# A six-layer decoder on one core: one order of whole steps for all engines, replaced by an order of its own for each engine

## The chip, the cores and the metric

The kernel runs on one core of one Trainium2 chip, as one program. The time is the device time of one execution in microseconds (us); lower is better.

## The reference, cut to what matters

64 sequences of 64 tokens with 128 features pass through six layers. Each layer adds its result to its input and normalizes every token (no scale, no shift). In the code's numbering the normalizations are 0 to 5.

```python
x = ln(x + causal_attention(x))                    # norm 0: 16 heads of 8, projections with biases
x = ln(x + sum_e gate[:, e] * (relu(x @ A[e]) @ B[e]))   # norm 1: dense, all 8 experts, gates from ctx and tok
x = ln(x + top2_experts(x, hidden 128))            # norm 2: weights are the two largest scores themselves
x = ln(x + running_mean(x))                        # norm 3: a causal mean over the sequence
x = ln(x + cross_attention(x, ctx, ctx))           # norm 4: one head of 128, 64 keys per sequence
x = ln(x + top2_experts(x, hidden 512))            # norm 5: weights are a softmax of the two largest scores
```

## The kernel before, in words

The 4096 tokens are 8 groups (`g`) of 4 tiles of 128 tokens. Everything is float32. For the two top-2 layers (called stage 3 and stage 6 after their place in the code) the groups form three parts `p`: groups 0 to 2, 3 to 5, and 6 and 7. When the last group of a part has been scored (`router`), a step `route` counts the tokens of each expert, gives each token a slot in a buffer in memory that is sorted by expert, and writes the expert of every block of 128 slots. GpSimd (POOL) then scatters the rows with indirect DMAs, two for each tile (L689). The blocks, 31, 31 and 23 of them for the three parts, are loaded four at a time (`rows_in`), turned on TensorE (`rows_turn`), go through `s_up` and `s_down` with the weights of their expert, and are stored again (`rows_out`). In stage 3 a unit of work is four blocks, in stage 6 one. The weights and biases of a block are loaded into small rings by `stage` and `stage_b`. POOL gathers the results back by group (`gather`, L701), and `combine` weighs and adds them on VectorE (DVE).

The work is cut into steps, tuples such as `("s_up", p, st, k)`. A function lists the steps of each of nine **tracks** in order: attention; the dense layer; norm 1 with the scoring and routing of stage 3; the expert blocks of stage 3; two tracks for what follows it (`second`, even and odd groups: gather, combine, running mean, cross attention, scoring for stage 6); routing of stage 6; its expert blocks; and the last combining. The list `TURNS`, written out in the kernel, says how many steps to take from each track in turn and so merges all tracks into **one order of steps**. Five engine programs, TensorE (PE), ScalarE (ACT), VectorE (DVE), GpSimd (POOL) and SyncE (SP, which issues most of the DMAs), each run through this one list and emit their share of every step in which they have one. So each engine works strictly in order, with semaphore waits ahead of what depends on another engine, and any two engines meet any two steps in the same order. A wait holds everything that comes later on that engine.

Details that the prediction uses:
- `light` is four PSUM banks that nearly all small matmuls take in turn. `att_values` keeps its bank until `att_heads` has read it, `ln_turn` of norm 0 until `ln_split` has.
- `blocks` places the loads: the first loads of the rings stand ahead of a part's first `rows_in`, and each later load right after the unit that frees its place. `rows_in` of a part's first quad waits on SP for the scatter (L621).
- After a part's last `rows_out` SP waits until the stores have landed and then raises `stored[p]` (L634), for which `gather` waits.
- `ctx_l` of a group makes SP issue the load of the next group's context (L552), which TensorE's next `ctx_l` needs.
- `s_down` on DVE adds the bias and writes `rows_y`, a ring of two; it first waits until the store of two quads before has landed.
- In `router` of stage 6 DVE computes the gap between the two scores, ACT its exponential (L843), and DVE waits for it and goes on, all within one step.

## Time and profile before

| | |
|---|---|
| median of three runs | 991.52 us (985.9 to 994.04) |
| the profiled execution | 988.55 us |
| its span, first to last instruction | 986.8 us |
| mean granted TensorE clock | 0.89 of 2.4 GHz |
| TensorE busy | 778.7 us, 79% of the span |
| DVE, ACT, POOL busy | 537.5, 477.5, 386.3 us |

The profile is of one execution; its time is 1.75 us over its span and 2.97 us under the median. Busy time of an engine is the union of its instructions. Idle time of an engine is put down to what released it (an instruction of another engine, a DMA, or "issue", where the profile shows no releaser).

### The profile page before, as it was taken

The numbers are of one execution on the slowest core, as the hardware profiler recorded it, in microseconds if no ns is written. First come the engines' busy times: TensorE is split into PE (matmuls) and PEld (weight loads), VectorE is DVE, ScalarE is ACT, GpSimd is POOL, SyncE is SP. The second block draws the span as 40 slices with busy tenths as digits, with TensorE's granted clock in tenths as the row PEclk, the third lists the DMA queues.
The fourth block names the chain that finished last, engine by engine and source line by source line (L and its number), as shares of the span: only waits on it lengthen the run. The fifth ranks groups of instructions, "written<-read, shape, count | busy, mean of one in ns | idle before, by whom it ended". The sixth has DMA issues, their size and how long they took to land.

```text
span 986.8 us, 18417 instructions
## 1 busy us (share of the span) xinstructions
PE 778.7 (79%) x5936; PEld 641.6 (65%) x5936; DVE 537.5 (54%) x2028; ACT 477.5 (48%) x1215; POOL 386.3 (39%) x425
## 2 busy tenths in 40 slices
PE   5779899797997999966699887487977778867840
PEld 2357677676786688843577775366877568857840
DVE  3566866667755577578557668354412436312223
ACT  2535345354344464355455634445645556634631
POOL 5505050140671602187370066724356153244233
PEclk9989989799898999989799978677999978987975
DMA  9600000000123422012232322425687356866741
GB/s 308 191 2 12 2 11 1 12 1 1 27 82 98 106 54 66 22 33 84 63 86 70 93 73 83 163 69 153 193 236 227 86 157 169 227 175 182 203 119 51
DMA packets 135662, 98.45 MB, mean 100 GB/s; under 512 B 24080, under 2 KB 119312, under 8 KB 135312
## 3 DMA queue, kind: packets, MB, share of 16 engines
q1 hardware_dynamic: 126656, 77.58, 28.4%
q0 software_dynamic: 8192, 16.79, 5.5%
q10 hardware_dynamic: 720, 2.90, 0.8%
q8 instruction: 50, 0.82, 0.3%
q14 instruction: 44, 0.36, 0.1%
HBM read 70.03 MB, written 27.20 MB: 99 GB/s over the span
## 4 chain that ended last, share of the span: by engine, by line
PE 48%; POOL 13%; DVE 12%; issue 9%; DMA 7%; ACT 7%; SPq 4%; POOLq 0%; DVEq 0%; ACTq 0%
PE mix L1248 8%; PE hid L1272 6%; PE mix L1293 5%; POOL rows_sorted L689 5%; ACT x_all L802 4%; PE light L1181 4%; POOL rows_back L701 3%; PE hid L1230 3%; PE hid L1231 3%; PE hid L1232 3%; PE light L1201 2%; DMA rows<-rows_sorted 2%; POOL picked L674 2%; DMA staged<-in_w_in 2%; POOL picked L677 2%
## 5 line engine op out<-in xcount | busy, mean ns | idle before, releaser
L701 POOL DMA_INDIRECT rows_back<-rows_done,slot x128 | 122.1, 954 | 181.9 <-ACT x_all L802 77.6
L689 POOL DMA_INDIRECT rows_sorted<-x_all,slot x128 | 127.9, 999 | 101.1 <-DVE slot L1057 63.5
L833 ACT ACTIVATE hidden_s<-hid,staged 128x128 f32<-128x128 f32 x425 | 119.9, 368 | 81.8 <-PE hid L1272 81.5
L1272 PE MATMUL hid<-rowsT,staged 128*128 128x128 f32 x850 | 125.1, 295 | 23.1 <-DMA staged<-in_w_in 13.4
L1272 PEld LDWEIGHTS hid<-rowsT,staged 128*128 128x128 f32 x850 | 113.2, 207 | 33.6 <-ACT rowsT L839 19.8
L1008 DVE TENSOR_TENSOR rows_y<-mix,staged_b 128x128 f32<-128x128 f32 (+2 forms) x107 | 39.3, 370 | 170.5 <-PE mix L1293 156.7
L1248 PEld LDWEIGHTS mix<-late 128*128 128x128 f32 x1024 | 122.2, 192 | 5.0 <-issue 1.3
L1248 PE MATMUL mix<-late 128*128 128x128 f32 x1024 | 124.0, 275 | 0.0
L1293 PE MATMUL mix<-late,hidden_s 128*128 x680 | 97.6, 290 | 4.6 <-ACT hidden_s L833 3.0
L776 ACT ACTIVATE shifted<-shifted 128x512 f32<-128x512 f32 x64 | 40.3, 630 | 119.5 <-DVE shifted L925 119.5
L819 ACT ACTIVATE late<-hid 128x512 f32<-128x512 f32 x128 | 73.0, 594 | 51.9 <-PE hid L1232 49.5
L990 DVE SCALAR_TENSOR_TENSOR z<-mix,gate,z 128x128 f32<-128x128 f32 x224 | 63.0, 344 | 59.5 <-PE mix L1248 58.8
L1293 PEld LDWEIGHTS mix<-late,hidden_s 128*128 128x128 f32 x680 | 89.7, 206 | 6.1 <-issue 5.8
L669 POOL TENSOR_TENSOR idle_pool<-att_pack 128x1 f32<-128x1 f32 x8 | 1.5, 193 | 229.7 <-DVE gate_src L911 229.7
L1181 PE MATMUL light<-k_x,q_m 128*128 128x512 f32 x128 | 70.9, 636 | 7.6 <-issue 4.1
L1230 PE MATMUL hid<-x_lo,w_hi 128*128 128x512 f32 x128 | 64.7, 506 | 8.3 <-issue 5.8
L922 DVE TENSOR_REDUCE row_max<-light 128x8 f32<-128x512 f32 x64 | 44.0, 688 | 37.9 <-PE light L1184 37.8
L802 ACT ACTIVATE x_all<-z,shift,rstd 128x128 f32<-128x128 f32 x128 | 52.3, 483 | 23.8 <-DVE shift L972 23.4
L674 POOL TENSOR_SCALAR picked<-gate_src 128x256 f32<-128x256 f32 x64 | 59.3, 926 | 2.7
L1231 PE MATMUL hid<-x_hi,w_hi 128*128 128x512 f32 x128 | 55.4, 433 | 0.0
L1232 PE MATMUL hid<-x_hi,w_lo 128*128 128x512 f32 x128 | 55.2, 432 | 0.0
L1257 PE MATMUL light<-att_pack,rows 128*128 128x128 f32 x170 | 29.8, 303 | 30.2 <-DMA rows<-rows_sorted 30.2
(144 smaller groups left out, 1394.8 us busy)
## 6 DMA issues: line engine op xcount, KB each, us to landing
staged<-in_w_in SPq DMA_DIRECT2D x85, 258.0 KB
staged_b<-in_b_out SPq DMA_DIRECT2D x170, 64.0 KB, 3.0
rows<-rows_sorted SPq DMA_DIRECT2D x38, 256.0 KB, 3.5
rows_done<-rows_y SPq DMA_DIRECT2D x38, 256.0 KB, 3.0
staged<-in_w_in SPq DMA_DIRECT2D x85, 64.5 KB
rows_sorted<-rows SPq DMA_DIRECT2D x2, 1984.0 KB, 13.0
x_all<-in_x SPq DMA_DIRECT2D x8, 256.0 KB, 6.8
rows_sorted<-x_all,slot POOLq DMA_INDIRECT x128
```

Of the source, the lines that this page charges most:

```text
L674: pool.tensor_scalar(one, gate_src[:, :, 1], float(e), None, ALU.is_equal).then_inc(is_e_done, 1)
L689: pool.indirect_dma_start(out=rows_sorted[p], out_offset=bass.IndirectOffsetOnAxis(slot[p, st][:, i, c:c + 1], 0), in_=x_all[:, PARTS[p][i ...
L701: pool.indirect_dma_start(out=rows_back[n % 2][:, c, i], out_offset=None, in_=rows_done[p], in_offset=bass.IndirectOffsetOnAxis(slot[p, st ...
L802: ins = act.activation(x_all[:, g, i], z_of(g, step[2])[:, i], ACT.Identity, bias=shift[k][:, i:i + 1], scale=rstd[k][:, i:i + 1])
L833: ins = act.activation(hidden_s[st][:, k % 2, j * P:(j + 1) * P], hid[:, n % 2, j * P:(j + 1) * P], ACT.Relu, bias=staged[st][:, r, place[ ...
L1181: pe.matmul(bank, q_m[:, b].rearrange("p a q -> p (a q)"), k_x[:, b // 2 % 2, b % 2].rearrange("p a k -> p (a k)"), start=True, stop=False ...
L1230: pe.matmul(hid[:, n % 2], w_hi[:, e, cols], x_lo[g % 2][:], start=True, stop=False)
L1231: pe.matmul(hid[:, n % 2], w_hi[:, e, cols], x_hi[g % 2][:], start=False, stop=False)
L1232: pe.matmul(hid[:, n % 2], w_lo[:, e, cols], x_hi[g % 2][:], start=False, stop=True).then_inc(hid_full[n % 2], 1)
L1248: ins = pe.matmul(mix[:, m % 2, i * D:(i + 1) * D], hidden[:, k % 2, c, i * P:(i + 1) * P], w_out[2][:, e, c], start=(c == 0), stop=(c == ...
L1272: ins = pe.matmul(hid[:, n % 2, c * P:(c + 1) * P], weights, rowsT[st][:, c if st == 3 else unit % 4], start=True, stop=True)
L1293: ins = pe.matmul(mix[:, m % 2, i * D:(i + 1) * D], hidden_s[st][:, k % 2, (i + c) * P:(i + c + 1) * P], flat[:, bass.ds(e * (CHUNKS[st] * ...
```

## The change

The nine tracks become eleven: the loads `stage` and `stage_b` leave `blocks` and form a track for each stage, in the order unit by unit, `stage` then `stage_b`. The POOL half of `route` becomes steps of its own, `scatter`, one for each group of the part. The exponential and the two shares of stage 6 leave `router` and become a step `shares` with its own buffer for each group (`gap`, `gap_exp`). The table `WORK` says which engines have a share in a kind of step. In place of `TURNS` a string `MERGED` names, sign by sign, a track **and an engine**: the next step of that track in which that engine has a share is the next one in that engine's program. So within a track each engine keeps the order of before, but between tracks each engine has an order of its own. All semaphore counts are taken from the order of the engine that raises them, and the PSUM banks are handed out along the merged string, to the bank given back longest ago. The semaphores `stored` and SP's wait for the landing of a part's last stores go; `gather` waits for these stores on POOL itself. No arithmetic, no tile shape and no DMA size is changed.

```diff
+def staging(p, st):
+
+    return [(kind, p, st, j) for js in units(p, st) for kind in RING for j in js]
+
+
...
     us, n = units(p, st), len(quads(p))
-
-    def stage(kind, k):
-        return [(kind, p, st, j) for j in us[k]] if k < len(us) else []
-
-    out = []
-    for kind, ring in RING.items():
-        out += [x for k in range(ring[st]) for x in stage(kind, k)]
-    out += [("rows_in", p, st, 0), ("rows_in", p, st, 1)]
+    out = [("rows_in", p, st, 0), ("rows_in", p, st, 1)]
     up, down = [], []
     for k, js in enumerate(us):
         q = js[0] // 4
         rows = [("rows_turn", p, st, q)] + ([("rows_in", p, st, q + 2)] if q + 2 < n else [])
-        up.append((rows if js[0] % 4 == 0 else []) + [("s_up", p, st, k)] + stage("stage", k + RING["stage"][st]))
-        down.append([("s_down", p, st, k)] + stage("stage_b", k + RING["stage_b"][st])
-                    + ([("rows_out", p, st, q)] if js[-1] == quads(p)[q][-1] else []))
+        up.append((rows if js[0] % 4 == 0 else []) + [("s_up", p, st, k)])
+        down.append([("s_down", p, st, k)] + ([("rows_out", p, st, q)] if js[-1] == quads(p)[q][-1] else []))
     out += up[0]
...
 
...
+def routing(p, st):
+    return [("route", p, st)] + [("scatter", p, st, k) for k in range(len(PARTS[p]))]
+
+
 def tracks():
 
 
     parts = range(len(PARTS))
-    routes = [[("route", p, 3)] if g == gs[-1] else [] for p, gs in enumerate(PARTS) for g in gs]
+    routes = [routing(p, 3) if g == gs[-1] else [] for p, gs in enumerate(PARTS) for g in gs]
     return (attention(), [x for g in range(GROUPS) for x in dense(g)] + [("w_last", 0)],
             [x for g in range(GROUPS) for x in norm(g, 1) + [("router", g, 3)] + routes[g]],
...
-TURNS = [50, 2, 0, 0, 0, 0, 0, 0, 0, 2, 5, 0, 0, 0, 0, 0, 0, 0, 10, 1, 0, 0, 0, 0, 0, 0, 0, 5, 2, 0, 0, 0, 0, 0, 0,
...
-def merged_steps():
-    out, lists = [], [list(x) for x in tracks()]
-    for n, more in enumerate(TURNS):
-        track = lists[n % len(lists)]
-        out += track[:more]
-        del track[:more]
-    assert not any(lists)
+            [x for p in parts for x in routing(p, 6)], [x for p in parts for x in blocks(p, 6)],
+            [x for p in parts for x in last(p)], [x for p in parts for x in staging(p, 3)],
+            [x for p in parts for x in staging(p, 6)])
+
+
+ENGINES = "PADGS"
+
+WORK = {"att_in": "PAG", "set_up": "PA", "att_k": "PA", "att_q": "PA", "att_v": "PD", "ctx_tok": "D", "ctx_in": "PDGS",
+        "att_keys": "D", "att_scores": "PDA", "att_turn": "PA", "att_values": "PA", "att_heads": "D", "att_out": "PD",
+        "w_split": "AG", "ln_stats": "DA", "ln_scale": "DA", "ln_turn": "PA", "ln_split": "D", "gates": "D", "up": "PA",
+        "down": "PD", "router": "PD", "shares": "AD", "route": "PD", "scatter": "G", "stage": "S", "stage_b": "S",
+        "rows_in": "S", "rows_turn": "PA", "s_up": "PA", "s_down": "PD", "rows_out": "S", "gather": "G", "combine": "D",
+        "cummean": "PD", "ctx_l": "PAS", "ctx_kv": "PA", "x_q": "PA", "x_scores": "PDA", "x_turn": "PA", "x_values": "PD",
+        "w_last": "S", "store": "S"}
+
+
+def work(step):
+
+    return WORK[step[0]] + ("G" if step[0] == "ln_turn" and step[2] == 3 else "")
+
+
+SIGNS = "ABCDEFGHIJKLMNOPQRSTUVWXYZabcdefghijklmnopqrstuvwxyz0123456789"
+MERGED = (
+    "AABDABCABABACEDCCCAACCBBAABBACBACBBACBAABBACDBABCDABBCDBAACDABDACBBAABBBACACCABBBBAACACBBACACACBBBCBCAACHGCC",
...
+
+
+def merged_work():
+
+    lists = {(t, e): [x for x in track if e in work(x)] for t, track in enumerate(tracks()) for e in ENGINES}
+    out = []
+    for sign in "".join(MERGED):
+        t, e = divmod(SIGNS.index(sign), len(ENGINES))
+        out.append((ENGINES[e], lists[t, ENGINES[e]].pop(0)))
+    assert not any(lists.values())
     return out
 
...
+def given_back(e, step):
+
+    if step[0] in ("att_heads", "ln_split"):
+        return ({"att_heads": "att_values", "ln_split": "ln_turn"}[step[0]], *step[1:])
+    if step[0] in LIGHT_USES and e == WORK[step[0]][1] and step[0] != "att_values":
+        return None if step[0] == "ln_turn" and step[2] in SPLIT else step
+    return None
+
...
 
 
-    def __init__(self, steps):
-        self.steps = steps
-        assert len(set(steps)) == len(steps)
+    def __init__(self, merged):
+        self.on = {e: [step for engine, step in merged if engine == e] for e in ENGINES}
         self.light, self.hid, self.mix, self.nth = {}, {}, {}, {}
-        light, hid, mix, seen = 0, 0, 0, {}
-        for step in steps:
+        light, hid, mix = 0, 0, 0
+        for step in self.on["P"]:
             self.light[step], self.hid[step], self.mix[step] = light, hid, mix
             light += LIGHT_USES.get(step[0], 0)
             hid += hid_uses(step)
             mix += mix_uses(step)
-            for kind in (step[0], (step[0], step[1]), (step[0], step[1] % 2, "s"), (step[0], step[-1], "n")) + (((step[0], step[2], "st"),) if len(step) == 4 else ()):
-                self.nth[step, kind] = seen.get(kind, 0)
-                seen[kind] = self.nth[step, kind] + 1
-        self.total = seen
-        self.place_banks()
-
-    def place_banks(self):
-
-        place = {step: n for n, step in enumerate(self.steps)}
-        free, used = [-1] * LIGHT, [0] * LIGHT
...
-                assert free[k] <= n
-                self.bank.append(k)
-                self.turn.append(used[k])
-                free[k] = back
-                used[k] += 1
-
-    def count(self, step, kind=None):
-
-        return self.nth[step, kind or step[0]] + 1
-
-    def count_before(self, step, kind):
-        return self.nth[step, kind]
+        for n, (e, step) in enumerate(merged):
+            if e == "P":
+                for _ in range(LIGHT_USES.get(step[0], 0)):
+                    k = min((k for k in range(LIGHT) if free[k] is not None), key=lambda k: free[k])
+                    self.bank.append(k)
+                    self.turn.append(used[k])
+                    free[k] = None
+                    used[k] += 1
+                    held.setdefault(step, []).append(k)
+            for k in held.pop(given_back(e, step), ()):
+                free[k] = n
...
                     sp.dma_start(rows_done[p].rearrange("(j s) d -> s j d", s=P)[:, 4 * q:4 * q + m],
                                  rows_y[st][:, n % 2, 0:m]).then_inc(rows_out[st][n % 2], 16)
-                    if q == len(quads(p)) - 1:
-                        for r in range(2):
-                            sp.wait_ge(rows_out[st][r], 16 * ((n + 2 - r) // 2))
-                        sp.sem_inc(stored[p], 1)
...
-                    p, st = step[1:]
-                    pool.wait_ge(slots_known, order.count(step))
+                elif kind == "scatter":
+                    p, st, k = step[1:]
+                    pool.wait_ge(slots_known, order.count("D", ("route", p, st)))
                     pool.wait_ge(zeroed, 16 * len(PARTS))
-                    for i in range(TPART[p]):
+                    for i in range(TILES):
                         for c in range(2):
                             pool.indirect_dma_start(
-                                out=rows_sorted[p], out_offset=bass.IndirectOffsetOnAxis(slot[p, st][:, i, c:c + 1], 0),
-                                in_=x_all[:, PARTS[p][i // TILES], i % TILES], in_offset=None).then_inc(scattered[p], 16)
+                                out=rows_sorted[p],
+                                out_offset=bass.IndirectOffsetOnAxis(slot[p, st][:, TILES * k + i, c:c + 1], 0),
+                                in_=x_all[:, PARTS[p][k], i], in_offset=None).then_inc(scattered[p], 16)
                 elif kind == "gather":
                     st = step[2]
-                    p, n = PART[g], order.nth[step, "gather"]
-                    pool.wait_ge(stored[p], 1 if st == 3 else 2)
+                    p, n = PART[g], order.count_before("G", step)
+                    last_out = nth_of(("rows_out", p, st, len(quads(p)) - 1))
+                    for r in range(2):
+                        pool.wait_ge(rows_out[st][r], 16 * ((last_out + 2 - r) // 2))
                     if n >= 2:
                         past_use = gathers[n - 2]
-                        pool.wait_ge(x_done, order.count(("ln_scale", past_use[1], 2 if past_use[2] == 3 else 5)))
+                        pool.wait_ge(x_done, order.count("A", ("ln_scale", past_use[1], 2 if past_use[2] == 3 else 5)))
                     for i in range(TILES):
                         for c in range(2):
...
-                    act.activation(gap_exp[:], gap[:], ACT.Exp).then_inc(gap_exp_done, 1)
+                elif kind == "shares":
+                    act.wait_ge(routed, order.count("D", ("router", g, 6)))
+                    act.activation(gap_exp[g][:], gap[g][:], ACT.Exp).then_inc(gap_exp_done, 1)
...
-                        dve.tensor_tensor(gap[:], top[:, :, 1], top[:, :, 0], ALU.subtract).then_inc(gap_done, 1)
-                        dve.wait_ge(gap_exp_done, n)
-                        link(dve.tensor_scalar(exp_1[:], gap_exp[:], 1.0, None, ALU.add))
-                        link(dve.reciprocal(weights[:, :, 0], exp_1[:]))
-                        dve.tensor_tensor(weights[:, :, 1], gap_exp[:], weights[:, :, 0], ALU.mult)
+                        dve.tensor_tensor(gap[g][:], top[:, :, 1], top[:, :, 0], ALU.subtract)
                     link(dve.tensor_tensor(hit[st][:, a:a + TILES],
                                            iota.unsqueeze(1).unsqueeze(1).to_broadcast([P, TILES, 2, E]),
                                            top_atf[:].unsqueeze(3).to_broadcast([P, TILES, 2, E]), ALU.is_equal))
                     dve.tensor_tensor(taken_e[p, st][:, a:a + TILES], hit[st][:, a:a + TILES, 0],
                                       hit[st][:, a:a + TILES, 1], ALU.add).then_inc(routed, 1)
+                elif kind == "shares":
+                    weights = share[PART[g], 6][:, first_tile(g):first_tile(g) + TILES]
+                    dve.wait_ge(gap_exp_done, order.count("A", step))
+                    link(dve.tensor_scalar(exp_1[:], gap_exp[g][:], 1.0, None, ALU.add))
+                    link(dve.reciprocal(weights[:, :, 0], exp_1[:]))
+                    dve.tensor_tensor(weights[:, :, 1], gap_exp[g][:], weights[:, :, 0], ALU.mult)
                 elif kind == "route":
```

Decoded, three stretches of the orders read as follows (S and B are `stage` and `stage_b`).

```
SP, end of stage 6 of part 1 and start of part 2
before: S.30 B.30 rows_out.6 rows_out.7 | S.0 S.1 S.2 B.0 B.1 B.2 B.3 rows_in.0 rows_in.1
after:  S.30 B.30 rows_out.6 | S.0 B.0 S.1 B.1 S.2 B.2 | rows_out.7 | rows_in.0 rows_in.1
SP, ahead of stage 6 of part 0
before: S.0 S.1 S.2 B.0 B.1 B.2 B.3 rows_in.0 rows_in.1 ctx_l(3) w_last ctx_l(4)
after:  S.0 B.0 S.1 B.1 S.2 B.2 ctx_l(3) w_last rows_in.0 rows_in.1 ctx_l(4)
PE, from att_out of group 1 to ln_turn of its norm 0 (att: steps of the attention of group 2)
before: att_out att_v ln_turn
after:  att_out up down up down att_v down ctx_in 3 att_turn 3 att_scores att_values att_in ln_turn
```

The remaining lines of the diff replace `order.steps` by `order.on["P"]` (or another engine's letter) and the old counts by the new ones.

## Rows read from the trace of the kernel before

**Rows 1.** Page, part 1: busy us, share of the span, instructions.
```profile
PE 778.7 (79%) x5936; PEld 641.6 (65%) x5936; DVE 537.5 (54%) x2028; ACT 477.5 (48%) x1215; POOL 386.3 (39%) x425
```
**Rows 2.** Busy time by stretch: us; PE, PEld, DVE, ACT, POOL busy; clock; DMA share, GB/s.
```profile
57.00:250.00 193.00, 169.18 (x1353) 133.50 (x1354) 132.59 (x391) 87.39 (x182) 44.61 (x54) 0.92 0.02 5
...
298.00:325.00 27.00, 18.09 (x138) 15.99 (x136) 14.80 (x38) 11.06 (x30) 3.13 (x3) 0.84 0.40 110
...
419.00:490.00 71.00, 47.41 (x337) 31.34 (x326) 48.80 (x181) 36.63 (x84) 48.77 (x51) 0.83 0.20 59
...
560.00:598.00 38.00, 31.66 (x212) 28.30 (x211) 24.52 (x120) 14.37 (x35) 16.01 (x17) 0.87 0.28 78
598.00:690.00 92.00, 60.43 (x342) 48.49 (x341) 47.63 (x269) 43.05 (x113) 49.31 (x51) 0.74 0.40 123
690.00:793.00 103.00, 78.89 (x617) 72.26 (x616) 33.59 (x153) 53.24 (x169) 45.58 (x48) 0.94 0.66 189
793.00:893.00 100.00, 78.37 (x610) 73.67 (x611) 35.47 (x199) 56.09 (x180) 40.95 (x43) 0.88 0.65 181
...
951.50:986.80 35.30, 0.00 (x0) 0.00 (x0) 11.55 (x67) 7.88 (x22) 15.10 (x16) 0.54 0.23 65
```
**Rows 3.** Timeline of PE: start us, us, instruction, [idle before it, its releaser].
```profile
123.29 1.08 PE L1218 MATMUL light<-att_pack,x_all 128*128 128x128 f32 x4 [4.60 <-ACT x_all L802]
...
304.46 1.09 PE L1257 MATMUL light<-att_pack,rows 128*128 128x128 f32 x4 [6.08 <-DMA rows<-rows_sorted]
...
478.95 2.07 PE L1170 MATMUL light<-ctxT,ffn_pack 64*128 64x512 f32 x2 [7.63 <-DVE z L1097]
...
571.50 0.76 PE L1230 MATMUL hid<-x_lo,w_hi 128*128 128x512 f32 x1 [5.14 <-issue]
...
635.68 1.03 PE L1165 MATMUL light<-att_pack,ctx_l 128*64 128x128 f32 x4 [8.68 <-issue]
...
793.75 1.08 PE L1257 MATMUL light<-att_pack,rows 128*128 128x128 f32 x4 [6.14 <-DMA rows<-rows_sorted]
...
879.64 1.15 PE L1293 MATMUL mix<-late,hidden_s 128*128 x8 [0.54 <-ACT hidden_s L833]
892.57 1.09 PE L1257 MATMUL light<-att_pack,rows 128*128 128x128 f32 x4 [11.78 <-DMA rows<-rows_sorted]
...
947.86 3.58 PE L1293 MATMUL mix<-late,hidden_s 128*128 x16 [1.49 <-DVE rows_y L1008]
```
**Rows 4.** Timeline of SP: start us, us, DMAs issued, in two stretches.
```profile
629.11 0.93 SPq L621 DMA_DIRECT2D rows<-rows_sorted  x2
630.09 0.51 SPq L552 DMA_DIRECT2D ctx_l<-in_ctx  x1
...
883.87 1.42 SPq L596 DMA_DIRECT2D staged<-in_w_in  x3
885.86 2.23 SPq L610 DMA_DIRECT2D staged_b<-in_b_out  x4
888.18 0.93 SPq L621 DMA_DIRECT2D rows<-rows_sorted  x2
```
**Rows 5.** Page, part 6: DMA issues, KB each, median us from issue to landing.
```profile
rows<-rows_sorted SPq DMA_DIRECT2D x38, 256.0 KB, 3.5
```
**Rows 6.** Groups by line: count, busy us, mean ns, idle before and its releasers.
```profile
L689 POOL DMA_INDIRECT rows_sorted<-x_all,slot x128 | 127.9, 999 | 101.1 <-DVE slot L1057 63.5 <-issue 37.5
...
L701 POOL DMA_INDIRECT rows_back<-rows_done,slot x128 | 122.1, 954 | 181.9 <-ACT x_all L802 77.6 <-SPq L634 68.2 <-issue 36.1
```
**Rows 7.** Timeline of DVE: start us, us, instruction, [idle before it, its releaser].
```profile
567.45 0.69 DVE L1008 TENSOR_TENSOR rows_y<-mix,staged_b 128x512 f32<-128x512 f32 x1 [3.20 <-DMA rows_done<-rows_y]
...
944.95 1.14 DVE L1072 SCALAR_TENSOR_TENSOR rows_back<-rows_back,share,x_all 128x128 f32<-128x128 f32 x4 [5.28 <-DMA rows_back<-rows_done,slot]
```
**Rows 8.** Who waited for whom: us in total, times, longest us.
```profile
ACT gap_exp L843 <- DVE gap L1031: 19.2, 8, 4.0
...
PE light L1321 <- DVE headsT L941: 4.1, 2, 2.4
```

153 lines of the change are left out of this document (86 added, 67 removed), and 54 rows, old and new, of the table TURNS.

## The prediction, made before the changed kernel ran

> **What bounds the kernel now.** The page's first part comes first [rows 1]: no engine is full, TensorE with 778.7 us of 986.8 is far ahead of the others. So the span is TensorE's work, its idle time (208.1 us) and what a slower clock adds. The second view cuts the span into stretches [rows 2]. After the last matmul 35.3 us are left, in which POOL gathers the last two groups. The other 172.8 us of idle time lie unevenly: 31.6 in 598 to 690, 24.1 in 690 to 793, 23.8 in 57 to 250, 23.6 in 419 to 490, 21.6 in 793 to 893. The granted clock of these stretches is lowest where idle time is densest (0.74 and 0.83). It has two levels, 1.2 and 2.4 GHz, so a mean of 0.74 is about half of the time at the lower one, where a matmul takes twice as long. Busy time x (1 - clock) is then the time that the lower level costs: 60.43 x 0.26 = 15.7 us in 598 to 690, 13.5 in 57 to 250, 9.4 in 793 to 893, 8.1 in 419 to 490, 4.7 in 690 to 793, 4.1 in 560 to 598, 2.9 in 298 to 325. That is 58 us, an estimate. So an idle time of 4 us and more is paid almost twice. The third view is PE's own timeline, with what ended each idle time [rows 3].
>
> **What the idle times are.** They are of three kinds.
> First, TensorE stands at a step whose input is a chain on other engines, while other tracks have work that the common order puts later. The 4.60 us ahead of `ln_turn` [rows 3] stand for three alike (at 123, 182 and 244 us). The chain there is attention's result, statistics on DVE and ACT, the scaling on ACT; only `att_v` lies between. The 7.63 us at 471 wait for `x_values`, whose bias addition on POOL stood behind a scatter of 24 DMAs.
> Second, a queue is held by a wait for something that the next in line doesn't need. SP issued `rows_in` at 629.11 when the scatter had landed, and only then, at 630.09, the context load that TensorE's next `ctx_l` needed [rows 4]: 8.68 us idle [rows 3]. At 879.64 TensorE does the last unit of part 1; SP then waits for the landing of the last store, issues three and four ring loads from 883.87 and 885.86, and `rows_in` at 888.18; TensorE goes on at 892.57 after 11.78 us. The 6.14 us at 793 are the same border one part earlier. At 566 DVE stood in `s_down` for a store (3.20 us [rows 7]) and behind it was `ln_split`, on which a dense block hung: 5.14 us.
> Third, real dependence: the first rows of part 0 (6.08 us at 304), the tail.
>
> **The change, part by part.** Instructions and bytes stay, so TensorE's work at full clock stays. The sum is made against the profiled execution, 988.55 us.
> *Border loads (SP).* After the change the first ring loads of a part stand ahead of the last `rows_out` of the part before, and `rows_in` right behind it, with no wait for the landing. What is late next: the eviction, two issues of about 0.45 us each and a load of 3.5 us [rows 4, 5], some 4.7 us. That saves 7 of 11.78 if the scatter is done by then. `route` of part 2 now stands one unit later in PE's order; its 16 DMAs take 16 x (0.999 + 0.29) = 20.7 us [rows 6], and some ten units of 2.3 us (8 matmuls up and 8 down, 1.15 us each [rows 3]) stand between, so 1 to 2 us of this may come back. I take 5.5 and, for the border at 793 where the same 4.7 us replace 6.14, 1.4: 7 us in 793 to 893 and before, bounds 3 to 12.
> *Context load ahead of `rows_in`, and the steps around it (598 to 690).* `ctx_l(3)` and the last weight load now precede `rows_in` on SP, so the 8.68 us go. Next late is `rows_turn` of part 0, which waits for the scatter itself; it stands just behind `ctx_l` in PE's order. The stretch loses 31.6 + 15.7 = 47.3 us in all. Cross attention of the groups 3 to 5 is in the new PE order laid between expert units of stage 6, where before it ran mostly in a row. I take 20, bounds 5 to 34.
> *`ln_turn` of norm 0 (57 to 250).* Between `att_out` and `ln_turn` PE's order had `att_v` alone in groups 0 to 3; now it has one attention sequence in group 0, and in groups 1 to 3 five to eight dense steps and three to five sequences, well over the 4.60 us that were missing. These idle times and the lower clock behind them make up most of 23.8 + 13.5 = 37.3 us. Against it: attention without dense work between. Counting in both orders the sequences that have no matmul of a dense or expert step since the last one, the attention of all groups has 33 before and 28 after, so no price there, though groups 1 and 2 have one and two more. I take 22, bounds 5 to 30.
> *First rows of part 0 (298 to 325).* The expert units of stage 3 now stand some 40 to 70 steps later in PE's order, long after the rows have landed. I take 8 of 8.9 + 2.9, bounds 4 to 11. The price is that everything behind part 0 starts later; the steps of attention and the dense layer that moved ahead fill PE.
> *First cross attention (419 to 490).* It is laid between units of part 1 and dense block 6; the bias addition still stands behind scatters on POOL. I take 14 of 23.6 + 8.1, bounds 5 to 24.
> *`ln_split` behind `s_down` (560 to 598).* The split of block 7 now stands behind `combine` of group 3 instead, which waits for a gather. I take 5 of 6.3 + 4.1, bounds 0 to 9.
> *Interleaved expert stages (690 to 793).* Loads of both stages share SP more finely; the DMAs run at 0.66 of their time [rows 2], so there is little slack. I take 4, bounds -4 to 12.
> *Shares.* ACT waited 19.2 us in eight `router` steps for DVE [rows 8]; that goes. ACT is not the bound, so nothing of its own is counted. The scatter pieces add waits that are already met: nothing, unless POOL becomes late (below).
> *Tail.* Its chain keeps its steps: 0.
> Sum: 7 + 20 + 22 + 8 + 14 + 5 + 4 = 80 us, bounds 18 to 132. These orders were written down ahead of the run, as the old one was, and in the old one, 172.8 us of idle time show how far that misses. No row prices new waits; nothing to all of the 80 are the bounds. I take a third, 27, since each of the three kinds of idle time has a successor named above that is shorter but there. Net 53: 988.55 - 53 = 935.5; the median of before lies 2.97 above its profiled run, so **938 us**.
>
> The trace puts about 58 us on the lower clock [rows 2]. The Trainium skill ("TensorE: Matmul & The Clock Gate", Part 1, "What's actually happening") says that for modelling the ramp costs under 1% of a typical span; by that, idle times would be worth their own length only and about a fifth less would come back, some 11 us. The rows speak against it for this kernel: 58 of 986.8 is 6%.
>
> **The rivals.**
> *Half of it.* `light` has four banks, and an `att_values` bank is held until DVE's `att_heads`. Such waits are in the trace (4.1 us in two, longest 2.4 [rows 8]). With more attention ahead of the dense work banks may run out, so that TensorE waits for DVE instead of ACT: the 22 and the 14 us are lost, 80 - 36 = 44, less a third: 988.55 - 29 + 3 = 962. Against it: the 4.60 us were ended by the scaling on ACT, not by a bank's reader. The Trainium skill ("Perfetto Trace Analysis", "Optimization Strategy") reads bubbles that repeat on the engine that should be full as a possible lack of SBUF or PSUM; by that rule this rival is the likelier one.
> *Nothing.* Stalls move one step on, as at the split behind `combine`: about 985.
> *Slower.* A gather holds DVE. `combine` waits on DVE for POOL's gather, and DVE's order has evictions of PSUM behind it. The trace shows it once before the tail: DVE waited 5.28 us in `combine` and TensorE's next unit came 1.49 us late [rows 7, 3]. With part 0's expert work moved later, eight gathers of stage 3 (each eight DMAs, 8 x (0.954 + 0.28) = 9.9 us [rows 6]) come closer to their `combine`. If each of eight holds DVE so long that TensorE loses 7.5 us, that is 60 us, more than the 53, and it decides from 6.6 us each: about 998 to 1005.
> *More.* Fewer idle times keep the clock at 2.4 GHz: the third isn't lost and 10 us more of the 58 come back: 988.55 - 90 + 3 = 902.
>
> **How the numbers follow.** Forecast (915 to 960) 0.54; half 0.17 (960 to 981); nothing 0.09; slower 0.07; more (under 915) 0.13. The range 903 to 982 leaves out about 0.06 below and 0.15 above. Within 1%, about what a measurement of this kernel can tell from no change, is 981.6 to 1001.4. Faster 0.54 + 0.17 + 0.13 = 0.84, same 0.09, slower 0.07.
>
> **What would show it.** PE's busy time falls through the clock, not through instructions: mean clock from 0.89 to 0.92 or more. No idle time over 3 us ahead of `ln_turn` in the first 300 us. At the border of parts 1 and 2 in stage 6 an idle time of 5 to 7 us instead of 11.78. No `ctx_l` waiting behind `rows_in`. SP's waits at L634 gone. The tail 35 us as before. The forecast is wrong if DVE shows long waits for gathers in front of evictions, if `light` takes show up as waits for `att_heads`, or if the scatter lies on the chain at a border.

## The result, and the profile after

The changed kernel takes 866.97 us (median of four runs, 865.86 to 873.08), beside 988.71 us for the kernel before on the same chip: a ratio of 0.8792, 95% interval 0.8754 to 0.883. It is faster, as forecast, but by 121.7 us where some 53 were expected, and the time lies below the predicted range. The profiled execution took 867.52 us, its span 865.7. One run further down, `b_fit`, has one slow execution among its four (987.95 us, the profiled one): its median of 974.5 us takes that one in, its ratio leaves it out, and its trace isn't read.

First the page's part 1 of the changed kernel, to set beside [rows 1]: busy us, share of the span, instructions.

```profile
PE 731.2 (84%) x5898; PEld 608.5 (70%) x5936; DVE 538.5 (62%) x2028; ACT 475.7 (55%) x1215; POOL 387.7 (45%) x425
```

TensorE does the same instructions in 47.5 us less. (The trace has 38 matmul records fewer, 5898 beside 5936, all of one small bfloat16 matmul; PEld has 5936 in both. The 64 such records of the kernel before add 0.09 us each to its busy time, so by an estimate 3 to 4 of the 47.5 us are missing records, and the idle time is as much too long.) Its idle time before the last matmul fell from 172.7 to 99.5 us, and the tail is 35.0 us after 35.3. These two, 73.2 + 47.5, are the gain.

Next the windows of the changed kernel, to set beside [rows 2] (us; PE, PEld, DVE, ACT, POOL busy; clock; DMA share, GB/s). The stretches are cut so that TensorE has done as much work at their ends as at the ends of the stretches shown for before; work is busy time x granted clock, summed over windows of 2 us, and scaled to the total (708.0 before, 704.3 after). Busy time less work is what the lower clock costs: 70.7 us before, 26.9 us after.

```profile
56.00:227.00 171.00, 161.85 (x1345) 126.26 (x1363) 125.38 (x335) 85.32 (x175) 45.90 (x55) 0.97 0.03 7
274.00:290.00 16.00, 14.09 (x126) 10.27 (x128) 13.87 (x40) 7.51 (x17) 12.63 (x12) 1.00 0.34 96
382.00:433.00 51.00, 38.40 (x342) 27.40 (x345) 36.98 (x107) 24.83 (x60) 36.22 (x37) 0.97 0.53 146
502.00:540.00 38.00, 32.06 (x205) 28.22 (x204) 33.00 (x163) 17.95 (x42) 22.52 (x25) 0.87 0.22 67
540.00:596.00 56.00, 50.16 (x356) 43.57 (x355) 36.41 (x206) 38.70 (x109) 36.24 (x38) 0.85 0.59 176
596.00:682.00 86.00, 72.88 (x609) 68.78 (x608) 29.67 (x147) 50.74 (x160) 40.59 (x42) 0.96 0.79 226
682.00:772.00 90.00, 76.03 (x621) 68.54 (x621) 46.83 (x255) 61.89 (x191) 43.54 (x46) 0.97 0.70 195
830.70:865.70 35.00, 0.00 (x0) 0.00 (x0) 8.99 (x49) 4.19 (x12) 15.08 (x16) 0.52 0.17 51
```

Read at equal work, the changed kernel's lead grows so (us; the forecast is the gross term, before the third was taken off):

| stretch of before | after | gained | forecast |
|---|---|---|---|
| 57–250 | 57.1–226.6 | 23.5 | 22 |
| 250–298 | –273.9 | 0.7 | |
| 298–325 | –290.8 | 10.1 | 8 |
| 325–419 | –382.3 | 2.5 | |
| 419–490 | –433.0 | 20.3 | 14 |
| 490–560 | –502.1 | 0.9 | |
| 560–598 | –540.2 | −0.1 | 5 |
| 598–690 | –596.3 | 35.9 | 20 |
| 690–951.4 | –830.7 | 26.9 | 4 + 7 |
| sum | | 120.7 | 80 |

Now TensorE's timeline of the changed kernel, to set beside [rows 3]: start us, us, instruction, [idle before it, its releaser].

```profile
182.96 0.78 PE L1212 MATMUL light<-att_pack,x_all 128*128 128x128 f32 x4 [1.85 <-DVE headsT L935]
...
511.86 1.09 PE L1212 MATMUL light<-att_pack,x_all 128*128 128x128 f32 x4 [5.49 <-ACT x_all L797]
...
562.70 1.04 PE L1159 MATMUL light<-att_pack,ctx_l 128*64 128x128 f32 x4
...
673.09 1.08 PE L1251 MATMUL light<-att_pack,rows 128*128 128x128 f32 x4 [5.67 <-DMA rows<-rows_sorted]
...
768.84 1.09 PE L1251 MATMUL light<-att_pack,rows 128*128 128x128 f32 x4 [5.39 <-DMA rows<-rows_sorted]
```

The 4.60 us ahead of `ln_turn` of norm 0 are gone; 1.26 to 1.86 us are left in the three places, and what ends them is DVE's `att_heads`, which gives back a bank. No `ctx_l` waits. The border of parts 1 and 2 costs 5.39 us instead of 11.78. Before, 14 idle times were over 3 us; now 6 are, the longest 5.67.

And SP's timeline at the three places, to set beside [rows 4]: start us, us, DMAs issued.

```profile
540.96 0.39 SPq L548 DMA_DIRECT2D ctx_l<-in_ctx  x1
556.76 0.93 SPq L617 DMA_DIRECT2D rows<-rows_sorted  x2
...
667.87 0.38 SPq L625 DMA_DIRECT2D rows_done<-rows_y  x1
668.35 1.03 SPq L617 DMA_DIRECT2D rows<-rows_sorted  x2
...
763.91 0.38 SPq L625 DMA_DIRECT2D rows_done<-rows_y  x1
764.89 0.93 SPq L617 DMA_DIRECT2D rows<-rows_sorted  x2
```

The context load goes out 16 us ahead of `rows_in`, not behind it, and at the borders `rows_in` follows the last store within a microsecond.

### The profile page after: what moved, and what is told of

Read it like the earlier page. It is cut to its first block, busy times and chain, and to the rows that moved or that the text cites. A ratio compares the mean times of both kernels' runs of the same rounds, so it can differ in the third digit from the quotient of the medians.

```text
span 865.7 us, 18385 instructions
## 1 busy us (share of the span) xinstructions
PE 731.2 (84%) x5898; PEld 608.5 (70%) x5936; DVE 538.5 (62%) x2028; ACT 475.7 (55%) x1215; POOL 387.7 (45%) x425
## 4 chain that ended last, share of the span: by engine, by line
PE 36%; POOL 19%; issue 15%; DVE 11%; DMA 9%; ACT 4%; SPq 4%; another core or an unknown queue 1%; POOLq 0%; ACTq 0%; DVEq 0%
PE mix L1242 9%; POOL rows_back L696 9%; POOL rows_sorted L681 8%; PE light L1175 4%; PE hid L1266 3%; DMA rows_back<-rows_done,slot 3%; PE hid L1224 2%; PE hid L1225 2%; PE hid L1226 2%; PE mix L1287 2%; PE light L1195 2%; DMA staged<-in_w_in 2%; ACT x_all L797 2%; PE light L1183 2%; PE light L1204 1%
## 5 line engine op out<-in xcount | busy, mean ns | idle before, releaser
L1266 PE MATMUL hid<-rowsT,staged 128*128 128x128 f32 x850 | 121.4, 289 | 21.6 <-DMA staged<-in_w_in 15.1
L1266 PEld LDWEIGHTS hid<-rowsT,staged 128*128 128x128 f32 x850 | 108.9, 201 | 31.7 <-issue 19.4
L1002 DVE TENSOR_TENSOR rows_y<-mix,staged_b 128x128 f32<-128x128 f32 (+2 forms) x107 | 39.3, 369 | 116.7 <-PE mix L1287 115.4
L1287 PE MATMUL mix<-late,hidden_s 128*128 x680 | 92.1, 279 | 4.8 <-ACT hidden_s L828 4.0
L666 POOL TENSOR_SCALAR picked<-gate_src 128x256 f32<-128x256 f32 x64 | 56.9, 889 | 85.1 <-DVE gate L908 82.4
L1287 PEld LDWEIGHTS mix<-late,hidden_s 128*128 128x128 f32 x680 | 83.9, 194 | 8.4 <-issue 8.2
L771 ACT ACTIVATE shifted<-shifted 128x512 f32<-128x512 f32 x64 | 40.2, 628 | 67.3 <-DVE shifted L919 67.1
L1224 PE MATMUL hid<-x_lo,w_hi 128*128 128x512 f32 x128 | 59.6, 466 | 0.3 <-issue 0.2
L669 POOL TENSOR_TENSOR picked<-picked,gate_src 128x256 f32<-128x256 f32 x64 | 51.8, 810 | 5.3
L775 ACT ACTIVATE probsT<-light 128x512 f32<-128x512 f32 x64 | 37.5, 585 | 27.9 <-PE light L1183 27.9
L1225 PE MATMUL hid<-x_hi,w_hi 128*128 128x512 f32 x128 | 51.5, 403 | 0.0
L1226 PE MATMUL hid<-x_hi,w_lo 128*128 128x512 f32 x128 | 51.5, 402 | 0.0
```

Source lines behind the costliest of these rows:

```text
L1224: pe.matmul(hid[:, n % 2], w_hi[:, e, cols], x_lo[g % 2][:], start=True, stop=False)
L1225: pe.matmul(hid[:, n % 2], w_hi[:, e, cols], x_hi[g % 2][:], start=False, stop=False)
L1226: pe.matmul(hid[:, n % 2], w_lo[:, e, cols], x_hi[g % 2][:], start=False, stop=True).then_inc(hid_full[n % 2], 1)
L1266: ins = pe.matmul(hid[:, n % 2, c * P:(c + 1) * P], weights, rowsT[st][:, c if st == 3 else unit % 4], start=True, stop=True)
L1287: ins = pe.matmul(mix[:, m % 2, i * D:(i + 1) * D], hidden_s[st][:, k % 2, (i + c) * P:(i + c + 1) * P], flat[:, bass.ds(e * (CHUNKS[st] * ...
```

## The experiments

Theory 1, mine: the gain is what the new plan lays on TensorE between the steps of one track; the engines' freedom adds little. Theory 2: it needs orders that differ between engines. Other rivals: SP's queue, the code pieces. All ratios are to the kernel before, run on the same chip; brackets are 95% intervals. Where times of two runs are subtracted, the runs may be from different chips; by the ratios these differences come out up to 4 us otherwise.

### The pieces and SP's moves

`o_new` runs the changed code in the old order of steps, `o_queue` moves three things on SP in it, `n_queue` puts these things back to their old places in the changed kernel, with SP's wait for the landing as well. The edits are shortened, in part to words.

```diff
 # o_new
-order = Order(merged_work())
+order = Order([(e, step) for step in old_steps for e in work(step)])
 # o_queue, as well, on SP alone
+first ring loads of (p, 6) ahead of rows_out of (p - 1, 6), the last one   # p = 1, 2
+ctx_l(3), w_last ahead of rows_in(0, 6, 0)
 # n_queue: MERGED kept, on SP alone
+ring loads of (p, 6) behind that rows_out, and SP waits for its landing
+ctx_l(3), w_last behind rows_in(0, 6, 1)
```

> The changed code (scatters and shares as own steps, no landing wait on SP, new banks) with the old list of turns, loads in their old places, each scatter right after its route and the shares right after their router. Theory 1 (the pieces themselves are worth nothing, the orders make the gain): 980 to 992 us. Rival (the pieces free DVE and SP, and a good part of the gain is theirs): 970 us or less.

> As the old order in the changed code, plus SP's three moves alone: the first ring loads of parts 1 and 2 of stage 6 stand ahead of the last store of the part before, and the context load of ctx_l(3) and the last weight load ahead of the first rows_in of stage 6. Theory 1 (SP's moves are worth what the prediction counted, 7 us at the borders and 8 to 13 us at the context load, and no more): 963 to 978 us. Rival (SP's queue is where most of the gain is): under 930 us. Rival (they move to other waits): 980 us or more.

> The changed kernel with SP's old places at three spots: the first ring loads of parts 1 and 2 of stage 6 behind the last store of the part before and SP's wait for the landing, the context load of ctx_l(3) and the last weight load behind the first rows_in of stage 6. In the old order the same three moves gave 13.6 us (983.5 to 969.9). Theory (they are worth their own 10 to 18 us here too): 877 to 886 us. Rival (in the new plan a late load is covered by other tracks): 867 to 872 us. Rival (SP's queue is worth more when TensorE has no slack): over 890 us.

Measured: `o_new` 983.49 us, 0.9974 [0.9938, 1.0011]: the pieces and the landing wait can't be told from nothing by themselves. `o_queue` 969.92 us, 0.9844 [0.9762, 0.9926], 13.6 us under `o_new`. `n_queue` 881.78 us, 0.896 [0.888, 0.904], 14.8 us over the changed kernel. So SP's moves are worth some 14 us in either plan, and the other 105 us come from elsewhere.

But they are not the same 14 us. In the old order the wait for the context load goes with SP's move (8.68 us before, 7.46 in `o_new`, nothing over 2.4 in `o_queue`). In the new plan it is gone without the move. Timelines of SP and then of TensorE in `n_queue`:

```profile
556.48 0.93 SPq L639 DMA_DIRECT2D rows<-rows_sorted  x2
557.46 0.51 SPq L570 DMA_DIRECT2D ctx_l<-in_ctx  x1
```

```profile
562.23 0.60 PE L1184 MATMUL light<-att_pack,ctx_l 128*64 128x128 f32 x4
...
678.21 1.09 PE L1276 MATMUL light<-att_pack,rows 128*128 128x128 f32 x4 [11.14 <-DMA rows<-rows_sorted]
...
782.65 1.09 PE L1276 MATMUL light<-att_pack,rows 128*128 128x128 f32 x4 [11.32 <-DMA rows<-rows_sorted]
```

The context load is again issued behind `rows_in`, but TensorE comes to `ctx_l` 4.8 us later and does not wait. What `n_queue` loses lies at the two borders, 22.46 us of idle time beside 11.06 in the changed kernel.

### One order for all engines

Three kernels take the new plan as one common order of whole steps again, all five engines following it, and differ in where a step stands: where its first share stood (`c_all`; this is TensorE's order, unchanged), where DVE's share stood (`c_byD`), at the mean of its shares (`c_avg`).

```diff
+rank = place of the first share of each step     # c_byD: of DVE's share; c_avg: mean of the shares
+merged = [(e, step) for step in sorted(rank, key=rank.get) for e in work(step)]
 self.on = {e: [step for engine, step in merged if engine == e] for e in ENGINES}
```

> The new plan as one common order of whole steps: each step stands where its first share stood, and all five engines follow that order again (241 of ACT's 580 steps, 234 of DVE's 513, 20 of SP's 453 change places; TensorE's order stays). Theory 1 (the gain of 122 us comes from what the plan lays on TensorE between the steps of one track, and the engines' freedom adds little): 868 to 890 us. Rival (the gain beyond the forecast 53 us needs each engine's own order, because a common order makes each stall reappear one step on): 930 us or more, with idle times of 3 us and more ahead of TensorE's steps again.

> The new plan as one common order of whole steps again, but each step stands where DVE's share of it stands in the new plan (ACT's or TensorE's, where DVE has none), and all five engines follow it. Theory 2 (no one order fits TensorE and DVE, because TensorE must run ahead into other tracks while DVE finishes a chain): 925 to 975 us, with TensorE now waiting for inputs in DVE's order. Rival (the common order with 961.0 us was only an unlucky one: it put the emptying of TensorE's banks ahead of DVE's own chains): 870 to 900 us.

> The new plan as one common order, each step at the mean of the places of its shares. Theory 2: 925 to 970 us. Rival (a compromise order gives most of the gain without own orders): 870 to 900 us.

Measured: 961.03 us, 0.9725 [0.9658, 0.9792]; 994.59 us, 1.0097 [1.0068, 1.0126]; 1018.39 us, 1.0319 [1.0264, 1.0374]. Theory 1 fell: with TensorE's new order unchanged, 94 us are lost as soon as the others follow it. `c_all` has 167.1 us of idle time before its last matmul, nearly as much as the kernel before. One of its idle times, from the timelines of DVE, ACT and then PE of `c_all`:

```profile
491.87 1.14 DVE L1076 SCALAR_TENSOR_TENSOR rows_back<-rows_back,share,x_all 128x128 f32<-128x128 f32 x4 [11.92 <-DMA rows_back<-rows_done,slot]
...
494.23 0.69 DVE L926 TENSOR_REDUCE row_max<-light 128x8 f32<-128x512 f32 x1
```

```profile
495.67 0.63 ACT L781 ACTIVATE shifted<-shifted 128x512 f32<-128x512 f32 x1 [12.45 <-DVE shifted L929]
...
497.31 0.67 ACT L850 ACTIVATE xT<-light,ffn_pack 128x512 f32<-128x512 f32 x1
```

```profile
498.12 1.12 PE L1339 MATMUL light<-xkT,xT 128*64 128x64 f32 x16 [11.98 <-ACT xT L850]
```

DVE stands in a `combine` for its gather; the scores behind it in line are late, ACT waits for those and evicts `xT` for TensorE only after them. That is the mechanism of the prediction's slower rival. It shows with the common order alone: the changed kernel waits for gathers nearly as long (40.2 us in nine `combine`, longest 14.0, beside 45.8 in seven, longest 14.6, in `c_all`), yet no idle time of its TensorE is over 5.7 us. `c_byD` and `c_avg` came out slower than even theory 2 had them (975 and 970 us at most); they change TensorE's order as well, so more than one thing differs there.

### Which engine needs an order of its own

TensorE, SP, POOL and the banks stay as in the changed kernel; ACT and DVE follow TensorE's order (`c_da`), DVE alone does (`c_dve`), or ACT and DVE share an order that is not TensorE's (`c_two`).

```diff
 self.on = {e: [step for engine, step in merged if engine == e] for e in ENGINES}
+for e in "DA":                       # c_dve: "D"
+    self.on[e].sort(key=rank.get)    # c_two: rank is the mean place of the shares of ACT and DVE
```

> The changed kernel with its own banks, POOL and SP on their own new orders; only ACT and DVE follow the common order of whole steps (TensorE's order). The common order of all five took 961.0 us, the changed kernel 867. Theory 2 (own orders of ACT and DVE carry the difference of 94 us, because a share that waits holds the evictions behind it): 940 to 965 us. Rival (POOL's and SP's own orders, or the banks, carry most of it): under 900 us.

> Only DVE follows the common order; TensorE, ACT, POOL and SP keep their own. Theory 2, with the freedom of DVE as its larger half (DVE waits in its order for gathers and for TensorE): 905 to 945 us. Rival (the freedom of ACT is what counts: ACT's waits for DVE were 128.6 us in the common order and 67.1 in the changed kernel): 870 to 890 us.

> TensorE, POOL and SP keep their own orders; ACT and DVE share one order, each step at the mean of the places of its two shares. Theory 2a (what counts is that TensorE's order differs from that of the two engines which empty its banks): 868 to 895 us. Theory 2b (each of the three needs its own, since ACT waits for DVE within a step as well): 915 us or more.

Measured: `c_da` 974.32 us, 0.984 [0.9755, 0.9926]; `c_dve` 961.34 us, 0.9766 [0.9687, 0.9846]; `c_two` 884.19 us, 0.8961 [0.8899, 0.9024]. DVE's order alone decides 94 us; I had expected less of it (905 to 945 us for `c_dve`). One order for ACT and DVE, other than TensorE's, costs 17 us. The banks were handed out for the changed kernel's order and may not suit these; but `c_all`, whose banks were handed out anew, is as slow as `c_dve`. How the two orders of DVE differ is seen ahead of `ln_turn` of group 2. In its own order DVE does `ln_scale(2,0) att_keys(4,0) att_heads(3,1) att_scores(3,7)`, in TensorE's `ln_scale(2,0) att_scores(3,7) att_keys(4,0) att_heads(3,1)`. Timeline of DVE, then of PE, in `c_dve`:

```profile
208.59 0.69 DVE L927 TENSOR_REDUCE row_max<-light 128x8 f32<-128x512 f32 x1 [0.77 <-PE light L1189]
209.32 0.69 DVE L930 TENSOR_TENSOR shifted<-light,row_max 128x512 f32<-128x512 f32 x1
209.93 1.22 DVE L899 TENSOR_TENSOR k_x<-kT,att_pack 128x1024 f32<-128x1024 f32 x1
...
211.97 0.42 DVE L946 TENSOR_TENSOR headsT<-light,inv_err 128x256 f32<-128x256 f32 x1
```

```profile
212.45 0.66 PE L1223 MATMUL light<-att_pack,x_all 128*128 128x128 f32 x4 [3.34 <-DVE headsT L946]
```

The same place on DVE in the changed kernel:

```profile
180.43 1.23 DVE L888 TENSOR_TENSOR k_x<-kT,att_pack 128x1024 f32<-128x1024 f32 x1 [0.61 <-ACT kT L747]
...
182.48 0.42 DVE L935 TENSOR_TENSOR headsT<-light,inv_err 128x256 f32<-128x256 f32 x1
182.82 0.68 DVE L916 TENSOR_REDUCE row_max<-light 128x8 f32<-128x512 f32 x1
```

In `c_dve` DVE first waits for TensorE's scores and works on them, and only then frees the bank that TensorE itself needs: 3.34 us of idle time against 1.85. The two largest groups of such waits, from the waits of `c_dve` and then of the changed kernel (us in total, times, longest):

```profile
PE light L1223 <- DVE headsT L946: 11.7, 4, 3.3
PE light L1142 <- DVE headsT L946: 7.8, 3, 2.7
```

```profile
PE light L1212 <- DVE headsT L935: 5.0, 3, 1.9
PE light L1204 <- DVE headsT L935: 4.7, 2, 2.4
```

So the mechanism of the rival "half" (banks held until `att_heads`) is real as well; own orders keep it small. All waits of TensorE for `headsT` together are 39.3 us in `c_dve` and 12.1 in the changed kernel, 27 of the 65.1 us of idle time that `c_dve` has more. Most of the rest are waits for ACT's `x_all` (23.2 us beside 10.0) and for DVE's `ctx_tok` (16.5 beside 5.5).

### Freedom, or only better places

DVE's own order and TensorE's have only seven pairs reversed among the 305 steps they share, where ACT's and TensorE's have 107 reversed among 472. What differs for DVE is that DVE's own steps (`att_heads`, the statistics, the scaling) stand ahead of the next emptying of a bank. A common order can say that too. Three kernels keep TensorE's order and put the steps without a share of TensorE as early as DVE has them.

```diff
-rank = place of the first share of each step
+rank = TensorE's place; for a step without one, just ahead of the next step of DVE's own order that has one
+       (never behind the next TensorE step of its track, nor ahead of the step before it in its track)
 # c_upd: DVE alone follows rank; c_upda: ACT and DVE; c_up: all, with banks placed anew
```

> Only DVE follows this better common order, ACT keeps its own. With the first common order this kernel took 961.3 us. Theory 2: 930 us or more. Rival (places of DVE's own steps): 868 to 885 us.

> The same common order for ACT and DVE alone; TensorE's order is the same in both, SP and POOL keep their own, the banks are those of the changed kernel. With the first common order this kernel took 974.3 us. Theory 2: 930 us or more. Rival (places of DVE's own steps): 870 to 895 us.

> The new plan once more as one common order for all five engines: TensorE's order unchanged, and the steps without a share of TensorE (att_heads, ln_stats, ln_scale, combine and the like) as early as DVE has them in its own order, that is ahead of the TensorE step whose result DVE empties next. DVE's order then differs from its own in 54 pairs instead of 159. Theory 2 (freedom between TensorE and DVE is what gains): 930 us or more. Rival (no freedom is needed: a common order gains nearly all, if DVE's own steps stand one emptying of a bank earlier): 870 to 895 us.

Measured: `c_upd` 895.29 us, 0.9061 [0.8994, 0.9128]; `c_upda` 949.4 us, 0.9592 [0.9505, 0.9678]; `c_up` 1010.74 us, 1.0225 [1.014, 1.031]. Neither side is quite right. For DVE places carry 66 of the 94 us. Whether the other 28 need an order that no common one can have isn't shown: `c_upd` still has 54 pairs of DVE's steps the other way round than DVE's own order, and only seven are among the steps shared with TensorE. Binding ACT to that order too costs 54 us more, so the order that ACT has of its own counts as well. ACT's waits for DVE's `shifted`, in `c_upd` and then in `c_upda` (67.1 us in the changed kernel, 119.5 in the one before):

```profile
ACT shifted L803 <- DVE shifted L951: 66.0, 34, 7.7
```

```profile
ACT shifted L803 <- DVE shifted L951: 106.2, 49, 9.2
```

`c_up` is no clean test: its rule moves SP's order in 95 of 453 places, where `c_all` moves 20, so its time can't be put down to DVE and ACT. Four common orders were tried for all engines, none under 961 us; that none exists isn't shown.

### The clock

Of the gain, 47.5 us are TensorE's shorter busy time, and 70.7 - 26.9 = 43.8 of them the clock. The three `b_` kernels are the kernel before with constant matmuls that fill idle times: they go into the bank just taken, ahead of the wait, and compute nothing that is used. `n_fill` does the same in the changed kernel. The edit, shortened:

```diff
 elif kind == "ln_turn":          # likewise rows_turn, ctx_l, ctx_kv, cummean, at chosen steps
     bank = take(u)
+    for _ in range(FILL.get(step, 0)):
+        pe.matmul(bank, identb, causal, start=True, stop=True)      # b_fill, bfloat16
+        pe.matmul(bank, ident, att_pack[:, 0:4 * P], start=True, stop=True)   # the others, float32
     pe.wait_ge(x_done, ...)
```

> The kernel before with extra matmuls: in ten of the steps where TensorE idles 4 to 12 us, 10 to 28 matmuls of two constants go into the bank that the step has just taken, ahead of its wait (148 matmuls, 33 us at 0.22 us each, shorter than the idle times). No idle time's end moves; only TensorE is kept busy in it. Theory 1 (an idle time also costs the clock behind it, so the clock's share of the gain comes by itself when idle times go): mean clock 0.92 or more, TensorE's other work 15 to 30 us shorter, 958 to 978 us. Rival (the clock is not set by these idle times, and its 47.5 us of the gain came otherwise): 986 us or more, clock 0.89.

> The kernel before with the same ten idle times filled with 88 float32 matmuls of 128x512 (some 0.43 us each, 38 us) instead of bfloat16 ones, which covered 28 us of idle time and took only 8 us off the time lost to the lower clock. Theory (the clock falls because TensorE idles there, the first filling was too thin): time lost to the lower clock under 45 us, 965 to 978 us. Rival (these idle times set only a small part of it): 52 us or more lost, 985 us or more.

> The kernel before with 49 constant float32 matmuls (0.90 us each in the run before, 44 us) in nine idle times, cut so that each filling ends ahead of what TensorE waits for; the longer filling covered 51 us of idle time, took 37 us off TensorE's other work, but ran 30 us over. Theory (an idle time costs the clock behind it, 0.5 us and more per us): other work 20 to 35 us shorter, kernel 955 to 970 us although it does more. Rival (the longer filling kept the clock up by its own length and not by covering idle time): 980 us or more.

> The changed kernel with 15 such matmuls in its four longest idle times that are left behind 400 us (ahead of ctx_in of group 7, ln_turn of norm 4 of group 2, the first rows_turn of parts 1 and 2 of stage 6). It loses 24 us to the lower clock in all. Theory (same): 5 to 12 us less lost, 856 to 863 us. Rival (the fillings delay what comes behind them by as much): 866 to 872 us.

Groups by line of the filling matmuls, of `b_fill` and then of `b_fill32` (busy us, mean ns | idle time before; that one is the step `ctx_kv(1)`, where the bank itself came late, so the filling missed it; a float32 matmul stands as two rows, so x176 are 88 of them):

```profile
L1124 PE MATMUL light<-mask_pack 128*128 128x512 bf16 x148 | 35.4, 394 | 6.5 <-DVE z L1102 6.5
```

```profile
L1124 PE MATMUL light<-att_pack 128*128 128x512 f32 x176 | 81.0, 616 | 5.7 <-DVE z L1102 5.7
```

| | time, us | ratio | TensorE without the filling | idle before the last matmul | mean clock |
|---|---|---|---|---|---|
| before | 988.71 | | 778.7 | 172.7 | 0.89 |
| `b_fill` | 987.79 | 1.0013 [0.9976, 1.0051] | 769.9 | 145.0 | 0.913 |
| `b_fill32` | 981.08 | 0.9934 [0.9889, 0.9978] | 741.7 | 121.4 | 0.938 |
| `b_fit` | 974.5 | 0.9845 [0.9781, 0.9909] | | | |
| changed | 866.97 | 0.8792 [0.8754, 0.883] | 731.2 | 99.5 | 0.943 |
| `n_fill` | 863.31 | 0.8737 [0.8681, 0.8793] | 727.4 | | 0.951 |

With 51.4 us of idle time covered, `b_fill32` does the same work in 37.0 us less, 0.72 us for each us covered; it gives most of it back, since the filling is 29.6 us longer than the idle time it covers, and at 981.08 us it misses the 965 to 978 of its theory. Cut to fit, `b_fit` does 49 matmuls more than the kernel before and is 15 us faster by its ratio. The three executions behind the ratio took 970.6 to 977.92 us at a mean clock of 0.919 to 0.93, the kernel before on that chip 984.33 to 993.4 us at 0.883 to 0.895; the theory had 955 to 970. `b_fill` covered 27.7 us and gave 8.8, and its time is its rival's. The change removed 73.2 us of idle time and 47.5 of busy time, 0.65 to 1, near `b_fill32`. Put right for the missing records (38 in the changed kernel, 35 in `b_fill32`), these two are 0.58 and 0.62, an estimate. So in these two kernels idle time is paid about 1.6 times. `n_fill` can't be told from the changed kernel; the intervals overlap.

That is no fixed price. `c_all` idles 167.1 us, 5.6 less than the kernel before, and `c_dve` 164.6; yet their mean clocks are 0.918 and 0.922, and TensorE does the same instructions, with no record missing, in 22.5 and 21.2 us less. So it isn't the sum of idle time alone that sets the clock; what else does was not tried.

### The border that is left

`n_rows` moves the first two row loads of part 1 of stage 6 ahead of the last store of part 0; `a_again` is the changed kernel on that chip.

```diff
 # SP
-rows_out(0, 6, 7) rows_in(1, 6, 0) rows_in(1, 6, 1)
+rows_in(1, 6, 0) rows_in(1, 6, 1) rows_out(0, 6, 7)
```

> The changed kernel with the first two row loads of part 1 of stage 6 ahead of the last store of part 0 on SP (in the changed kernel they come right behind it, and TensorE idles 5.68 us there). Theory (SP's place behind the last store is what the idle time is, the scatter has landed by then): 3 to 5 us faster than the changed kernel, 862 us. Rival (the rows wait for the scatter, or the next idle time takes it): no difference, 866 us.

> The changed kernel itself on the same chip, to compare the other runs of this call with: 866 to 868 us by all theories.

Measured: 865.4 us, 0.8765 [0.8725, 0.8806], beside 868.1 us, 0.8804 [0.8766, 0.8843]: not told apart. SP's timeline of `n_rows`, and its TensorE:

```profile
666.42 0.93 SPq L627 DMA_DIRECT2D rows<-rows_sorted  x2
667.40 0.94 SPq L635 DMA_DIRECT2D rows_done<-rows_y  x1
```

```profile
672.01 1.09 PE L1261 MATMUL light<-att_pack,rows 128*128 128x128 f32 x4 [5.32 <-DMA rows<-rows_sorted]
```

The loads went out 1.9 us earlier, but TensorE started 5.6 us after the issue where it was 4.7 (668.35 to 673.09), and the idle time only fell from 5.67 to 5.32. So the place behind the last store is not what the idle time is. The scatter isn't either: POOL's last one had ended at 659.05, and SP issued without a break up to `rows_in`. What is left is the load itself, 5.6 us from its issue; whether it could be issued ahead of the ring loads was not tried.

## Why the prediction came out wrong

**The bound and most of the mechanism held.** The three kinds of idle time were the right ones, nearly all shrank where they were named, and the signs to look for showed: mean clock 0.943 (0.92 or more), no idle time over 3 us ahead of `ln_turn` in the first 300 us, 5.39 us at the border, no `ctx_l` behind `rows_in`, the tail at 35.0 us. One cause was not the one named: the 8.68 us ahead of `ctx_l` are gone in `n_queue` too, where the load stands behind `rows_in`.

**The step that failed** is "I take a third, 27": on the sum none of it came. The allowance was argued from the old order's 172.8 us of idle time, as a measure of how far an order written ahead misses, and from a successor for each kind. But the old order was common to all engines, and where an order is shared a stall does move one step on: in `c_dve`, with the very same order on TensorE, only 25 of the some 120 us are left. With own orders the step that is late holds its own engine, and the others go on until they need it. That is what the first 598 us show, at equal work (us gained on the kernel before):

| stretch of before | forecast | changed | `c_dve` | `n_queue` |
|---|---|---|---|---|
| 0–598 | 49 | 58.0 | −26.3 | 58.8 |
| 598–690 | 20 | 35.9 | 36.6 | 40.1 |
| 690–951.4 | 11 | 26.9 | 19.1 | 9.4 |

Behind 598 DVE's own order decides little (62.8 us gained, 55.7 in `c_dve`); ACT's does, since with ACT bound as well, in `c_da`, 32.3 are left. There the terms were too small by themselves. The three successors that the prediction named did appear (`rows_in` at 5.4 us, waits for `att_heads` up to 2.4 us, DVE in `combine` for a gather), and the sum had them in already or TensorE had other work.

**Terms that were mis-sized**, from the table above. Context load and the steps around it: 20, came 35.9, above its bound of 34; of the 47.3 us lost there, I counted the load and part of cross attention, but of the idle time only some 6 us are left. `o_queue`, SP's moves alone, gains 5.7 us there; `n_queue`, the new plan without them, 40.1. So it is TensorE's new order that carries this stretch. Stage 6 behind 690 with its borders: 11 in all, came 26.9. Beside the kernel before the idle time at the borders held (17.92 us became 11.06, for a term of 7). But `n_queue`, with SP's old places in the new plan, gains only 9.4 us in this stretch, so SP's moves carry some 17 there and the finer interleaving, which I had put at 4 and 12 at most, some 9. First cross attention: 14, came 20.3. `ln_split`: 5, came nothing; in that stretch (502 to 540 us after) the changed kernel has its 5.49 us ahead of `ln_turn` of norm 4, a successor of the kind that the third stood for. **Terms that held:** `ln_turn` of norm 0 (22, came 23.5), first rows (8, came 10.1), shares and tail (nothing). The sum of 80 came as 120.7, inside its bounds of 18 to 132: the likeliest value was 40 us short and then cut by 27 more.

**Two readings of the prediction's own rows were off.** Its 58 us on the lower clock are the seven stretches that it lists; over the whole span it is 70.7. And "paid almost twice" does not come out of them: 47.3 / 31.6, 37.3 / 23.8 and 31.7 / 23.6 are 1.3 to 1.6.

**The rivals.** "More" was the right one in sign, yet its 902 us still took the 80 as given; it added only 10 us for the clock. "Half" and "slower" were real mechanisms in the wrong kernel: both are seen when DVE is bound to TensorE's order. **The Trainium skill's rules.** The lower clock cost 70.7 of 986.8 us before, 7%, and filling ten idle times took 37.0 us off TensorE's other work, so the measurement decides, for this kernel, against the ramp of under 1% of a typical span in the Trainium skill ("TensorE: Matmul & The Clock Gate", Part 1, "What's actually happening"). The Trainium skill ("Perfetto Trace Analysis", "Optimization Strategy") says that gaps that keep repeating can mean too little SBUF or PSUM. That agrees with `c_dve`, where waits for `light` banks held by `att_heads` recur (39.3 us), but there an order cured it (12.1 us), not a bank.

**What stays open.** Whether some common order could come near 867 us; what besides the sum of idle time sets the clock; and why the bfloat16 filling gave 0.32 us for each us covered and the float32 one 0.72, since the two differ in kind and in how much they cover.

## What to carry to other kernels

When several chains share in-order engines, look at what each engine does just ahead of a wait: an evicting engine that finishes its own ready work before it waits for the next result was worth 66 us here, with hardly an inversion between the two orders. Don't scale the losses of a new schedule from those of an old one that had another constraint; ask which engine a late step can still hold. And price idle time of TensorE with the clock behind it: in two of these kernels removing it was worth about 1.6 times its length, but in others the clock rose with nearly the same idle time, so read the clock of each trace.

## What the runs showed of the hardware that was not expected

Extra matmuls made a kernel faster: 49 constant ones, written into banks that were waiting anyway, took 15 us off the kernel before (0.9845 [0.9781, 0.9909], three executions). 35.4 us of bfloat16 matmuls in the idle times raised the mean clock from 0.89 to 0.913 and took 8.8 us off the other work, 81.0 us of float32 ones raised it to 0.938 and took 37.0 off; kind and amount were changed together. And the clock can rise with hardly less idle time: `c_all` idles 167.1 us where the kernel before idles 172.7, at a mean clock of 0.918 instead of 0.89.
